# Offsets kept as planes and a shared range test in the first layer of a four-layer convolution mixer

## The diff under test

The columns of `off_w`, `off_b`, `mask_w` and `mask_b` are reordered on the host, and `OM` is written as planes: for each point and axis, 16 x 8 neighbouring values. The work after the offset tiles is done in four parts as tiles arrive instead of two. ScalarE computes half of the hat values (first half x and y, second half y) after tile 8. Hats of the first half lie in two regions of their own (`hats0_x`, `hats0_y`).

The range test no longer uses GpSimd's reduction over partitions: VectorE compares each partition's largest offset with 1, TensorE adds these flags over the partitions with a matrix of ones, and VectorE reads the sum from PSUM and writes `within` and `beyond`.

The second half's softmax moves behind the first weight terms on VectorE and takes the factor `within` with it. GpSimd clears `Wd1` before it waits for the second mask. TensorE computes two offset tiles ahead of the last four turns back, and adds a weight term by matmuls of up to 384 columns, one for each run of neighbouring weights in a bank.

GpSimd's products are now n = 24, 26, 28, ... 46 and 49: one in the first half, twelve in the second. ScalarE's copies of the second half's weights follow the new list (13 of VectorE's). The general path normalises the second mask by itself.

```diff
-POOL_IN_FIRST_HALF = (19, 21, 24)
+POOL_PRODUCTS = (24, 26, 28, 30, 32, 34, 36, 38, 40, 42, 44, 46, 49)
...
+        OMn = OM.rearrange("p x o -> p (x o)").rearrange("p (m x g) -> p m x g", x=XX, g=GH)
...
-        hats = words(r1, 6 * NPT).rearrange("p (a k g) -> p a k g", a=6, k=K2)
-        wk = [words(r1 + 6 * NPT, NPT), mask[:, 0].rearrange("p k g -> p (k g)")]
+        hats0_x, hats0_y = (words(at, 3 * NPT).rearrange("p (a k g) -> p a k g", a=3, k=K2) for at in (r1 + HALVES * COLS, z_base))
+        wk = [words(r1 + NPT * j, NPT) for j in range(2)]
...
# TensorE
-            for t in range(8):
+            def turn_back(t):
...
-            for t in range(XX):
+            def offsets_and_masks(t):
...
+            for t in range(4):
+                turn_back(t)
+            for t in range(2):
+                offsets_and_masks(t)
+            for t in range(4, 8):
+                turn_back(t)
+            for t in range(2, XX):
+                offsets_and_masks(t)
...
+            pe.wait_ge(s_amax, 1)
+            pe.matmul(psum[:, 0, 0:1], ones, amax_all, start=True, stop=True).then_inc(s_om, 1)
...
-                for i in range(3):
-                    for j in range(3):
-                        bank, at = first_weight_at(slots[kx + i, ky + j])
-                        m = pe.matmul(psum[:, bank, at * XG:(at + 1) * XG], ident, wk[n % 2][:, (3 * i + j) * XG:(3 * i + j + 1) * XG],
+                for j in range(3):
+                    places = [first_weight_at(slots[kx + i, ky + j]) for i in range(3)]
+                    for bank, run in groupby(range(3), key=lambda i: places[i][0]):
...
+                        m = pe.matmul(psum[:, bank, at * XG:(at + len(run)) * XG].rearrange("p (i g) -> p i g", g=XG), ident,
+                                      term[:, j, run[0]:run[0] + len(run), :],
...
# VectorE
+            def highest_logits(hf, xs):
+                at = slice(xs.start * GH, xs.stop * GH)
+                me.link(v.tensor_reduce(sm_t[:, hf, at], logits[:, hf, :, xs].rearrange("p k x g -> p x g k"), AX.X, ALU.max))
+                v.tensor_tensor(mask_x[:, hf, :, xs], logits[:, hf, :, xs],
...
+            for part in range(4):
+                xs = slice(4 * part, 4 * part + 4)
+                for t in range(4 * part, 4 * part + 4):
                     dve.wait_ge(s_om, t + 1)
-                    v.tensor_tensor(OM[:, t, :], psum[:, t % 8, 0:NOM], omb, ALU.add).then_inc(s_ome, 1)
+                    v.tensor_tensor(OMn[:, :, t, :], psum[:, t % 8, 0:NOM].rearrange("p (m g) -> p m g", g=GH),
+                                    omb.rearrange("p (m g) -> p m g", g=GH), ALU.add).then_inc(s_ome, 1)
...
+            me.link(v.tensor_reduce(amax, amax_part, AX.X, ALU.max))
+            v.tensor_scalar(amax_all, amax, 1.0, None, ALU.is_le).then_inc(s_amax, 1)
+            highest_logits(0, xs)
+            dve.wait_ge(s_om, XX + 1)
+            me.add(v.tensor_scalar(within, psum[:, 0, 0:1], P - 0.5, None, ALU.is_gt))
+            v.tensor_scalar(beyond, psum[:, 0, 0:1], P - 0.5, None, ALU.is_le).then_inc(s_amax, 1)
+            highest_logits(1, xs)
+            dve.wait_ge(s_exp, 7)
...
+            me.upto(masked_hat(0))
+            weight_term(0)
+            weight_term(1)
+            hat_n = masked_hat(1)
+            weight_term(2)
+            me.upto(hat_n)
+            weight_term(3)
+            hat_n = masked_hat(2)
+            dve.wait_ge(s_exp, 8)
+            sum_n = me.add(v.tensor_reduce(sm_r[:, 1], mask[:, 1].rearrange("p k g -> p g k"), AX.X, ALU.add))
+            weight_term(4)
+            weight_term(5)
+            me.upto(sum_n)
+            rec_n = me.add(v.reciprocal(sm_t[:, 1], sm_r[:, 1]))
+            me.upto(hat_n)
+            weight_term(6)
+            me.upto(rec_n)
+            v.scalar_tensor_tensor(mask[:, 1], mask[:, 1], within, sm_t[:, 1].unsqueeze(1).to_broadcast([P, K2, XG]),
+                                   ALU.mult, ALU.mult).then_inc(s_mask, 1)
+            weight_term(7)
+            weight_term(8)
...
# ScalarE
+            act.wait_ge(s_ome, 8)
+            for dst, at in ((hats0_x, offs[:, 0, 0]), (hats0_y, offs[:, 0, 1]), (hats1_y, offs[:, 1, 1])):
+                hat_values(dst, at, early)
...
+            act.wait_ge(s_ome, XX)
+            hat_values(hats0_x, offs[:, 0, 0], late)
+            exponential(3, 0)
+            hat_values(hats0_y, offs[:, 0, 1], late)
...
+            exponential(3, 1)
             act.wait_ge(s_general, 1)
-            offs1_x = wk1.rearrange("p (k x g) -> p k x g", k=K2, g=GH)
-            a.activation(offs1_x, offs[:, 1, 0], ACT.Copy).then_inc(s_habs, 1)
...
# GpSimd
-            pool.wait_ge(s_amax, 1)
-            me.link(g.partition_all_reduce(amax_all, amax, P, bass.bass_isa.ReduceOp.max))
-            me.add(g.tensor_scalar(within, amax_all, 1.0, None, ALU.is_le))
-            me.link(g.tensor_scalar(beyond, amax_all, 1.0, None, ALU.is_gt))
+            pool.wait_ge(s_amax, 2)
             any_beyond = pool.value_load(beyond[0:1, 0:1], min_val=0, max_val=1)
             general_path(pool, g, any_beyond)
             g.memset(small[:, 442:443], 0.0).then_inc(s_general, 1)
-            pool.wait_ge(s_mask, 2)
-            me.link(g.tensor_scalar(mask[:, 1], mask[:, 1], within, None, ALU.mult))
             pool.wait_ge(s_hat[1], 1)
             me.add(g.memset(Wd1, 0.0))
+            pool.wait_ge(s_mask, 2)
```

More of the change, by code:

```diff
@@ L4 @@
 from contextlib import ExitStack
+from itertools import groupby
 import numpy as np
@@ L442, in mixer_kernel @@
             for j in ORDER:
-                for i in (range(ND), (3, 0, 4, 1, 2) if j == ORDER[0] else (0, 3, 1, 4, 2))[hf]:
+                first = len(plan)
+                shared = [n in POOL_PRODUCTS for n in range(first, first + ND)]
+                turns = [sorted(range(ND), key=lambda p: shared[p]).index(p) for p in range(ND)]
+                for i in turns if hf else range(ND):
                     plan.append((hf, j, i))
-        last = plan.index((1, ORDER[-1], 4))
-        plan[last], plan[-1] = plan[-1], plan[last]
+        by_pool = [n in POOL_PRODUCTS for n in range(len(plan))]
         last_of_half = [len(plan) // 2 - 1, len(plan) - 1]
         slots = {(i, j): n for n, (hf, j, i) in enumerate(plan[:len(plan) // 2])}
-        second = {(i, j): 3 * a + i for a, j in enumerate(ORDER) for i in range(3)}
-        second[3, ORDER[3]] = 15
-        by_pool = [n in POOL_IN_FIRST_HALF or (hf == 1 and (i, j) not in second) for n, (hf, j, i) in enumerate(plan)]
+        dve_second = [(i, j) for j in ORDER for i in range(ND) if not by_pool[plan.index((1, j, i))]]
+        second = {at: slot for slot, at in enumerate(dve_second)}
         def first_weight_at(slot):
@@ L1276, in _ @@
                                 ALU.mult, ALU.add).then_inc(s_x1n, 1)
[L1278 to L1281, removed]
-                    dve.wait_ge(s_om, t + 1)
-                    v.tensor_tensor(OM[:, t, :], psum[:, t % 8, 0:NOM], omb, ALU.add).then_inc(s_ome, 1)
[L1284 to L1300, removed]
+            logits = OMn[:, 4 * K2:].rearrange("p (h k) x g -> p h k x g", h=2)
@@ L1303, in _ @@
+            me.link(v.tensor_reduce(sm_r[:, 0], mask[:, 0].rearrange("p k g -> p g k"), AX.X, ALU.add))
+            me.link(v.reciprocal(sm_t[:, 0], sm_r[:, 0]))
+            v.tensor_tensor(mask[:, 0], mask[:, 0], sm_t[:, 0].unsqueeze(1).to_broadcast([P, K2, XG]), ALU.mult).then_inc(s_mask, 1)
+            dve.wait_ge(s_mask, 1)
             dve.wait_ge(s_hat[0], 1)
             dve.wait_ge(s_general, 1)
-            for ky in range(3):
-                n = me.add(v.scalar_tensor_tensor(hats[:, 3 + ky], hats[:, 3 + ky], within, mask[:, 0], ALU.mult, ALU.mult))
@@ L1307, in _, with masked_hat, weight_term @@
-            me.upto(n)
-            for n in range(9):
+            def masked_hat(ky):
+                return me.add(v.scalar_tensor_tensor(hats0_y[:, ky], hats0_y[:, ky], within, mask[:, 0], ALU.mult, ALU.mult))
+            def weight_term(n):
                 ky, kx = divmod(n, 3)
@@ new lines, in centre @@
+            def centre(dst, xs):
+                at = dst[:, 1].rearrange("p k (x g) -> p k x g", g=GH)[:, :, xs]
+                return a.activation(at, at, ACT.Identity, scale=-1.0, bias=hat_shift[:, 0:1])
+            early, late, whole = slice(0, 8), slice(8, XX), slice(0, XX)
+            act.wait_ge(s_ome, 8)
+            for dst, at in ((hats0_x, offs[:, 0, 0]), (hats0_y, offs[:, 0, 1]), (hats1_y, offs[:, 1, 1])):
+                hat_values(dst, at, early)
+            for part in range(2):
+                for hf in range(2):
+                    exponential(part, hf)
@@ new lines, in _ @@
+            for n, dst in enumerate((hats0_x, hats0_y, hats1_y)):
+                act.wait_ge(s_habs, n + 1)
+                centre(dst, early)
+            for hf in range(2):
+                exponential(2, hf)
+            act.wait_ge(s_ome, XX)
```

(8 more changed lines are left out.)

117 lines of the change are left out of this document (71 added, 46 removed).

## The computation

```
xproj  = z @ in_w + in_b                                # z: normalised input, channels last
x1     = gelu(layernorm(depthwise3x3(z) + dw_b))
offset = x1 @ off_w + off_b                             # 16 groups x 9 points x (x, y) per pixel
mask   = softmax((x1 @ mask_w + mask_b), over the 9 points)
out    = sum over points of mask * bilinear(xproj padded, point + offset)
x      = x + out @ out_w + out_b
```

## The kernel as it stood

| | |
|---|---|
| Median of three runs | 846.25 us (844.39 to 847.61) |
| Profiled execution | 846.58 us |
| Its span, first to last instruction | 844.9 us |
| Mean granted TensorE clock | 0.932 |
| Busy: TensorE, VectorE, ScalarE, GpSimd | 692.0, 559.9, 330.7, 350.5 us |

### Its profile

How to read it: one execution, slowest core, us unless ns; L and a number is a source line. 1 busy time by engine, 2 the same in 40 slices (tenths; PEclk the granted TensorE clock), 3 DMA queues, 4 the chain that set the end, 5 groups by cost and what they waited for, 6 DMA issues and landing times.

```text
span 844.9 us, 8797 instructions
## 1 busy us (share of the span) xinstructions
PE 692.0 (82%) x3446; PEld 376.2 (45%) x3446; DVE 559.9 (66%) x616; ACT 330.7 (39%) x454; POOL 350.5 (41%) x196
## 2 busy tenths in 40 slices
PE   1959346987986799999799999597999988898666
PEld 0656145777983465443211555243533343243222
DVE  6895878993957335301235323699999998762797
ACT  3603680002000433001344111379889867421433
POOL 5620029998650532000000000519999979400260
PEclk9989769999999899999978999798999999899789
DMA  5059100085102713900216300200000000000002
GB/s 177 0 80 153 17 2 1 1 118 97 24 1 73 251 74 144 402 27 1 100 65 209 125 1 0 80 0 1 1 1 1 1 1 2 1 1 1 13 0 99
DMA packets 37622, 49.51 MB, mean 59 GB/s; under 512 B 2628, under 2 KB 25988, under 8 KB 36252
## 3 DMA queue, kind: packets, MB, share of 16 engines
q1 hardware_dynamic: 37580, 48.94, 21.3%
HBM read 28.19 MB, written 10.49 MB: 46 GB/s over the span
## 4 chain that ended last, share of the span: by engine, by line
PE 50%; DVE 29%; POOL 8%; issue 5%; ACT 4%; DMA 3%; SPq 0%; POOLq 0%; DVEq 0%; ACTq 0%
DVE psum L406 14%; PE psum L822 8%; PE psum L760 6%; PE psum L932 3%; PE psum L793 3%; POOL arena L1930 3%; PE psum L1031 3%; PE psum L736 3%; POOL arena L1933 3%; PE psum L1059 2%; PE psum L918 2%; PE psum L896 2%; DVE psum L436 2%; PE psum L1154 2%; PE psum L695 2%
## 5 line engine op out<-in xcount | busy, mean ns | idle before, releaser
L406 DVE SCALAR_TENSOR_TENSOR psum<-arena,psum 128x1024 f32<-128x1024 f32 x120 | 154.6, 1289 | 3.8
L2006 POOL TENSOR_TENSOR arena<-arena 128x1024 f32<-128x1024 f32 x72 | 143.6, 2029 | 11.0 <-ACT arena L1773 10.4
L760 PE MATMUL psum<-arena 128*128 128x128 f32 x800 | 93.6, 277 | 12.9 <-DVE arena L477 8.9
L760 PEld LDWEIGHTS psum<-arena 128*128 128x128 f32 x800 | 88.6, 142 | 17.8 <-DVE arena L477 10.9
L477 DVE TENSOR_TENSOR arena<-arena,psum 128x2048 f32<-128x2048 f32 x38 | 83.9, 2285 | 17.4 <-ACT psum L1673 13.5
L1031 PE MATMUL psum<-arena 64*64 64x512 f32 x704 | 90.0, 627 | 0.9 <-ACT arena L1817 0.9
L1773 ACT ACTIVATE arena<-arena 128x1024 f32<-128x1024 f32 x76 | 87.2, 1179 | 4.5 <-POOL arena L2006 4.5
L1965 POOL MEMSET arena<- 128x864 f32 x1 | 0.8, 836 | 197.1 <-DVE arena L1403 197.1
L822 PE MATMUL psum<-arena 128*128 128x512 f32 x144 | 63.8, 602 | 0.0
L477 POOL TENSOR_TENSOR arena<-arena 128x2048 f32<-128x2048 f32 x12 | 43.6, 3651 | 13.5 <-PE psum L760 13.4
L747 PE MATMUL psum<-arena 128*128 128x128 f32 x162 | 21.4, 294 | 31.2 <-DVE arena L1312 31.2
(11 more groups left out here) (229 smaller groups left out, 1278.3 us busy)
## 6 DMA issues: line engine op xcount, KB each, us to landing
arena<-fc_w_dram SPq DMA_DIRECT2D x10, 1024.0 KB, 11.9
bounce<-arena SPq DMA_DIRECT2D x32, 256.0 KB, 2.0
arena<-bounce SPq DMA_DIRECT2D x32, 256.0 KB, 5.3
arena<-arena SPq DMA_DIRECT2D x16, 480.0 KB
arena<-x_dram SPq DMA_DIRECT2D x4, 512.0 KB, 5.0
out_dram<-arena SPq DMA_DIRECT2D x4, 512.0 KB, 2.6
arena<-sp_w_dram SPq DMA_DIRECT2D x1, 1152.0 KB
arena<-arena SPq DMA_DIRECT2D x8, 140.0 KB
```

The source lines that it names most:

```text
L406: return eng.scalar_tensor_tensor(dst, tap_view(t, a, b), wt, filter_acc, ALU.mult, ALU.add)
L760: m = pe.matmul(psum[:, 4 * hf + xx // 4, xx % 4 * P:(xx % 4 + 1) * P], prods[n % NB][:, xx * P:(xx + 1) * P], ident, start=(first and xx ...
L2006: g.tensor_tensor(dst, dst, tap_tmp(n), ALU.add).then_inc(s_ta, 1)
```

## On the chip

The edit saved 1.5% of the run time.

The changed kernel takes 832.10 us (median of four runs, 831.41 to 833.46); the kernel before, run with it, 845.32 (842.76 to 847.61). The ratio is 0.9846 with a 95% interval of 0.9813 to 0.988. The forecast was 832.5 within 828.0 to 839.5. The profiled execution took 831.41 us, its span 829.6; against the 846.58 of before that is 15.2 us less. Up to the last accumulated product the trace gives 14.6 of them (236.72 instead of 251.32), and 0.6 lies behind it. This 0.6 is not a gain of the change: the projection took 1.7 us longer (15.71 instead of 14.01), and the three layers behind it, which stay as they are, 2.4 less. In the ten traces of this document these layers, from the end of the projection to the span's end, took between 572.2 and 581.2 us.

What follows compares the result with a forecast made beforehand. No engine bounds everywhere; GpSimd's late Wd1 start and three queued products set the first half's end. 187.7 + 4.07 + 43.9 + 1.84 = 237.5 against 251.32, 13.8 us less: 832.8, at the median 832.5, range 828.0 to 839.5.

Steps and rivals of the forecast that it cites:

- the stated bound: TensorE's order in the offsets: taken as no gain, with bounds of 1 us gained and 1.2 us lost.
- the rival that VectorE falls behind: In the offsets, evacuations cost 1.0 rather than 0.61 us, ending 4 us late: 836.5; chance 0.11.
- the rival of low clock through the terms: In the weight terms, a sum costs up to 4.1 us, second mask 5.6 later: 838.1; chance 0.13.
- TensorE's wait: At the first half's end, GpSimd's product comes 1.6 us behind VectorE's, so GpSimd still ends the half.
- The meetings of VectorE and GpSimd: Weight terms eight and nine beside GpSimd: 3.56 us when delayed against 1.36, one of two taken as delayed.
- the rival in which they become the bound: In the second half, twelve GpSimd products at 4.6 us each take 55, 11 beyond TensorE: 843.5; chance 0.06.
- The pause: At the change of halves, TensorE idles 4.07 us waiting for ScalarE's copies.
- the low clock behind the pause: In the second half's products after TensorE's idle time, low clock adds 1.84 us, bounds 0 and 1.84.
- the rival that was slower than before: After the half's change TensorE stays at low clock, 25 products cost 24 us more: 854; chance 0.05.
- the one in which the clock is kept: At the half's change TensorE's clock does not fall, 1.84 us less: 830.7; chance 0.20.
- 5.6 for the low clock: Range's upper end: low clock in the weight terms makes the second mask and all behind it 5.6 us later.
- 2.7 for GpSimd: Range's upper end: GpSimd's building of Wd1, forecast 59.6 us, may take up to its bound of 62.3.

## Review

### Why the prediction was right

**Offsets.** The last tile was forecast out of PSUM at 92.87, and it was at 91.85. The microsecond lies at the stated bound and comes from TensorE's order, which I had taken at nothing. An evacuation into runs of eight kept its time (2.38 for four), so the rival that VectorE falls behind did not come about; the reduction of 1152 numbers took 1.35 (1.3), the strided maximum 0.64 (0.6), the subtraction 0.46 (0.4). From the last tile to the first half's sum VectorE needed 3.9 us (91.85 to 95.78) instead of 7.2 (92.87 to 100.09). That this comes from the planes and the four parts is argued from the timeline: no run puts the old layout or the two parts back. The larger matmuls changed little, a sum of a weight term takes 2.22 us instead of 2.27.

**Range test and weight terms.** Release at 98.2 (99.5), first term written at 103.1 (104.2), third term begun at 107.25 (108.6), second mask at 120.3 (122.0): each step has its forecast length, less the 1.1 to 1.7 us that it began earlier. The clock was 0.50 only in the first sum, as in the kernel before, and back at 1.00 from 107 on (0.93 on the mean from 104 to 126), so the rival of low clock through the terms is out as well.

**GpSimd.** From the second mask to Wd1's end 59.75 us (59.6), its product and check behind that, TensorE's wait 1.68 (1.6), the first half's end 186.1 (187.7). The meetings of VectorE and GpSimd were priced at one delayed term of two; the two took 5.05 us instead of 3.56 + 1.36 = 4.9, and GpSimd's first two hats 3.68 and 3.63 instead of 2.64. These lines of the chain of waits of the changed kernel show where it ends:

```profile
120.41 3.68 POOL arena L2004
124.16 3.63 POOL arena L2004
127.85 2.64 POOL arena L2004
130.56 2.71 POOL arena L2007
...
180.16 3.60 POOL arena L483
```

From 127.6 us VectorE makes products, whose weight it reads in PSUM, and from 127.85 on GpSimd's steps are short. The Trainium skill, SBUF — State Buffer, section "Who interferes with whom", says that a VectorE instruction with two inputs from SBUF contends with a GpSimd instruction that reads SBUF, and that one with at most one input from SBUF doesn't, outside certain modes that `tensor_tensor` does not have; the traces agree on both: two terms took 5.05 us beside GpSimd's hats and 2.62 where GpSimd waited for them, while VectorE's products took 2.20 and GpSimd's steps 2.64 to 2.73 side by side.

**Second half.** GpSimd's products took 3.61 to 3.65 us (forecast 3.65), twelve of them hidden: the rival in which they become the bound is out. (The old mean that spoke against it was only in part taken beside VectorE's products: from 193.30 to 206.83 VectorE made none.) One of them, not two, was finished when TensorE began, the second at 191.40; nothing waited for it. The pause was 4.08 (4.07). The term that was mis-sized is the low clock behind the pause: forecast 1.84 us with 1.84 as its upper bound too, measured 46.52 - 43.88 = 2.6 with the filled pause. I had taken the cost of before for a constant. In the trace of before TensorE ran at full clock for a microsecond behind its pause, and only then did the clock fall (0.50 from 194 to 197); these windows of before show its fall and its return (columns as in the earlier trace rows):

```profile
193.00:194.00 1.00, 1.00 (x11) 1.00 (x10) 0.29 (x1) 0.00 (x0) 1.00 (x1) 0.90 0.00 0
197.00:198.00 1.00, 1.00 (x10) 1.00 (x9) 0.00 (x0) 0.00 (x0) 1.00 (x1) 0.89 0.80 158
```

The clock lost there sums to 0.10 + 1.5 + 0.11 = 1.7 us. Here it fell 1.4 us before TensorE began at 190.20 and stayed low for 6.8 us where before it was 3.4, so 5.4 low microseconds fell on products: 0.4 + 2.0 + 0.32 = 2.7 us. The cost is no constant of the pause: with the range test on GpSimd the clock was low for 3.4 us only, from 0.5 us ahead of TensorE's start, and the 25 products took 45.28 us; in the versions that left a pause of 4.08 us empty, they took 45.28 to 46.70, which is 1.4 to 2.8 us more than at full clock. What decides between 3.4 and 6.8 us was not settled. The low clock took 6.8 us to end and not 4 at most, as the forecast had read from before, but it did not stay, so the rival that was slower than before is out, and so is the one in which the clock is kept.

So the waits and the hand-overs came as forecast. That the total came so close is in part luck: against the 832.8 of the profiled execution the half's change was 1.6 us better, the second half 0.8 worse, and 0.6 came from behind, where the projection lost 1.7 and the untouched layers happened to take 2.4 less; and the median of before was 0.9 us lower in the comparison than the one the forecast starts from. The upper end of the range was added up wrongly: 832.5 with 5.6 for the low clock and 2.7 for GpSimd is 840.8, not 839.5.

### What to carry to other kernels

When two engines share a half, see which of them would end it if the other were free: moving the share or starting it earlier gained 0 and 8 us alone, and 13 to 15 together. Place a step not where its input is ready, but where the engine that it sets free will not meet another one that reads two operands from SBUF: the same softmax, ahead of all nine terms instead of among them, cost all of the gain. A pause of some 4 us in TensorE was paid twice in these runs, once as idle time and once, with 1.4 to 2.8 us, in the products behind it, and useless transposes took back the second payment.

### What was not expected of the hardware

A pause of 2.15 us before the projection let the clock fall in the changed kernel: TensorE was idle from 236.7 to 238.9, the granted clock was 1.00 until 240 and 0.50 in this window of the changed kernel (columns as in the earlier trace rows):

```profile
241.00:242.00 1.00, 1.00 (x2) 0.34 (x1) 0.39 (x1) 0.00 (x0) 0.00 (x0) 0.50 0.00 0
```

The 32 matmuls took 15.71 us. In the kernel before and in the versions with the old share and with the range test on GpSimd, the pause was 2.15 to 2.16 us as well, and the same matmuls took 14.01. In the other five versions that left it empty the pause was 2.15 us too, and the matmuls took 15.3 to 15.7 us. One of these is the version with only the half's change filled, so the fall isn't left over from the pause there. So the length of a pause alone doesn't tell whether the clock falls. With this pause filled (the version with the hats on VectorE) they took 14.01 again. What makes the difference between equal pauses was not settled.
